# A graph layer's one-hot codes: the low digit from two 16-bit operations, slot one-hots from three comparisons

## The chip, the core and the metric

The kernel runs on one core of a Trainium2 chip. The metric is the device time of one execution in microseconds. A core has five engines that run side by side and wait for each other by semaphores: TensorE (PE; its weight loads are shown as PEld), VectorE (DVE), ScalarE (ACT), GpSimd (POOL) and SyncE (SP). Here POOL and SP issue nearly all DMAs.

## What is computed

One layer of a graph network on 6250 nodes of 128 features, with 200000 edges sorted by destination:

```python
h = jnp.maximum(_layernorm(x, axis=-1), 0.0)
msg = jnp.einsum('ed,fd->ef', h[src], W_msg)
agg = segment_sum(msg, dst) / jnp.maximum(deg, 1.0)[:, None]
out = jax.nn.relu(jnp.einsum('nd,fd->nf', h, W_self) + b_self + agg)
y = x + (out - mu) * jax.lax.rsqrt(var + 1e-5) * gamma + beta
```

`deg` is the number of edges that end in a node, `mu` and `var` are the mean and variance of a row of `out`.

## The kernel before

**Tiling.** The edges lie in 1600 chunks of 125 (`EC`), the destinations in 3125 windows of two nodes (`WIN`). A *step* is one chunk with one window that it touches; `G` = 120 steps make a *group*, and there are 40 groups (`NG`), the last one short. No edge's features are gathered. For each step the kernel counts, by matmuls of one-hot matrices, how often each of the 6250 sources (49 tiles of 128) has an edge to each of the window's two nodes; the counts, as a matrix of 128 x 240 per tile, are then multiplied with the node features.

**A chunk's row.** In the beginning VectorE and ScalarE make, for each chunk, a row of 313 float32 words (`ROW`): 125 destinations and three planes of 16-bit values: a source's high digit (0 to 7) and low digit (0 to 15) within its tile of 128 nodes, and its tile's number over 64 (`packed_h`, `pack_parts` at L699, the activations at L519 to L528). ScalarE stores the first rows (`chunk_head`, L534), GpSimd gathers those of groups 0 and 1 from there (L428, L429); then SyncE stores all rows (`chunk_rows`, L349). Behind that in SyncE's queue are the store of the flags `cont_rows`, the loads of the two weight matrices, and, when `cont_rows` has landed, the load of `same_win`, which tells whether a step goes on with the window of the step before. The rows of group g+2 are gathered when the tables of group g are done (`edge_rows`, L407).

**A group.** ScalarE turns destinations into `codes` (1 or 2 for the edges of the step's two nodes, `make_slots`). TensorE turns the planes by matmuls with an identity (`turn`, L985): the tables high digit, low digit, tile plus code, and code, in PSUM; ScalarE copies them, each value twice, into `tabs` (L457). VectorE then makes, once per group, the slot one-hots (L888, two comparisons of the code), the high digit's one-hot (L860) and the low digit's (L862, an fp8 byte per value; two bytes are later read as one 16-bit word), and in six batches of 20 steps (`onehots`, L868) the product of the two digits' one-hots, `oh_pairs` (L874), read as fp8, and the one-hot of tile and slot, `oh_cell` (L877). A batch feeds two units of TensorE's work, so a group has twelve units (`PPG`).

TensorE's unit u (`group`, L1064) is ten counts matmuls (L1011), for u >= 1 followed by a share of the products of the group before (L1021, 98 full-size matmuls in eleven shares, h as a high and a low float16 part). After unit 2 it does the degree counts (`count_degs`, L1025) and `turn` of the next group. Unit u's counts wait for its batch's one-hots, and for ScalarE's copy of the counts two units earlier (`slab`, L586). VectorE's degree scan (L828), which stands behind its third batch, waits for `count_degs`. Four batches of one-hots fit in the ring, so VectorE can be ahead by that much.

**Beside the counting.** From group 3 to 15 TensorE also does the product with W_self (L1051, L1059, L1061). From group 18 on, finished rows are read back and normalized: for an output batch of four tiles, VectorE adds the self part (L809), in the next group takes statistics (L635, L638) and shifts (L648, L649); in the group after that ScalarE normalizes one tile behind each of four units (L503), and VectorE multiplies by gamma and adds x and beta (L816, L818). Ten batches are done in this way, the rest at the end.

The order on each engine is written out by hand in `group` of the engine's block. The lines that matter here:

```python
v.tensor_tensor(low_oh[:, :, :].rearrange("p s (c e) -> p s c e", e=2),
                iota_low[...], tabs[:, par, 1, :, :]..., ALU.is_equal, saturate=False).then_inc(halves_ready, 1)
```

Of the kernel before, what the change touches and what calls it, by code (L numbers as in the profile page):

```python
# [20 lines left out]
def build_layer(nc, x, src, dst, w_msg, w_self, b_self, gamma, beta, out):  # L21
    N, D = x.shape
    E = src.shape[0]
    NP = 128
# [28 lines left out]
    ROW = EC + -(-3 * EC // 2)  # L53
# [6 lines left out]
    assert N == NWIN * WIN and 0 < RT < NP and EC * NCH == E and CP * CI == NCH and CI % 2 == 0  # L60
# [37 lines left out]
    low_oh = sb("low_oh", [EC, G, LOW], F8)  # L98
# [19 lines left out]
    packed_end = overlay(1, 0, CI * ROW * 4)[0:CP].rearrange("p (i w) -> p i w", i=CI)[:, :, 5 * EC:2 * ROW]
    packed_h = overlay(1, 0, CI * ROW * 4)[0:CP].rearrange("p (i w) -> p i w", i=CI)[:, :, 2 * EC:5 * EC].rearrange("p i (c e) -> p i c e", c=3)
# [11 lines left out]
    slot_oh = sb("slot_oh", [EC, WIN, G], F16)  # L131
# [25 lines left out]
    iota_low = sb("iota_low", [EC, LOW], F16)  # L157
# [15 lines left out]
    slot_sel = sb("slot_sel", [EC, WIN, WIN], F16)  # L173
    slot_src = sb("slot_src", [EC, WIN, WIN], F32)
# [45 lines left out]
    lows_i = sem("lows_i")  # L220
    packed_low = sem("packed_low")
# [12 lines left out]
    rows_padded = sem("rows_padded")  # L234
# [89 lines left out]
    with nc.Block() as block:  # L324
# [3 lines left out]
        def _(sp):  # L328
# [19 lines left out]
            sp.wait_ge(rows_padded, 1)  # L348
# [41 lines left out]
        def _(gp):  # L390
# [5 lines left out]
            nc.gpsimd.iota(slot_src[:, :, :], [[1, WIN], [-1, WIN]], base=0, channel_multiplier=0, allow_small_or_imprecise_dtypes=True).then_inc(iotas, 1)  # L396
            nc.gpsimd.iota(iota_low[:, :], [[1, LOW]], base=0, channel_multiplier=0, allow_small_or_imprecise_dtypes=True).then_inc(iotas, 1)
# [44 lines left out]
        def _(act):  # L442
# [77 lines left out]
            for h in range(2):  # L520
# [12 lines left out]
            act.wait_ge(rows_padded, 1)  # L533
# [91 lines left out]
        def _(v):  # L625
# [31 lines left out]
            v.memset(packed_end, 0.0).then_inc(rows_padded, 1)  # L657
# [8 lines left out]
            v.tensor_scalar(slot_sel[:, :, :], slot_src[:, :, :], 0.0, None, ALU.is_equal)  # L666
# [461 lines left out]
```

## Time and profile before

| | us |
|---|---|
| median of 3 runs (lowest to highest) | 809.79 (808.57 to 810.03) |
| profiled execution | 809.62 |
| its span, first to last instruction | 807.8 |
| TensorE busy | 712.4 (88%) |
| VectorE busy | 716.0 (89%) |
| ScalarE busy | 603.2 (75%) |
| GpSimd busy | 180.4 (22%) |

How to read it: the busy times are sums over stages that differ, so they tell little of what a single stage waits for. A matmul's end is modelled, and matmuls overlap: their pace is read from their starts. Where an engine idled, the profile names the instruction that ended the idle time.

### The profile page before, as it was taken

The page shows a single profiled execution, that of the slowest core. Times are in us where ns is not written, and L with a number is a line of the kernel's source. Part 1 is how long each engine was busy: PE and PEld are TensorE (multiplying, and loading weights), DVE is VectorE, ACT ScalarE, POOL GpSimd, SP SyncE. Part 2 cuts the span into 40 slices and gives each one's busy share as a digit, 9 for nine tenths or more (in the row PEclk, how much of TensorE's full clock was granted, in tenths as well). Part 3 has the DMA queues.
Part 4 walks back from the last instruction along what each step waited for, and adds up shares of the span by engine and source line. Part 5 has one row for each costly group of instructions (what it writes and reads, how often), then busy time and mean ns, then how long its engine had stood idle before and what let it go on. Part 6 is the DMA issues. An engine that isn't in the chain of part 4 may idle for free.

```text
span 807.8 us, 21924 instructions
## 1 busy us (share of the span) xinstructions
PE 712.4 (88%) x9331; PEld 651.1 (81%) x9331; DVE 716.0 (89%) x1222; ACT 603.2 (75%) x859; POOL 180.4 (22%) x94
## 2 busy tenths in 40 slices
PE   1233599999999999999999999999999999999991
PEld 1132499999999999999999898888989988989881
DVE  6894599888888888889999999999999999999946
ACT  4477477777777777777788887878878878888741
POOL 1110012333333333332232211222123122120010
PEclk9975699999999999999999999999999999999996
DMA  8580000000000000000010110101010101001002
GB/s 221 145 250 0 8 7 12 12 12 12 15 12 13 13 13 13 13 13 21 13 31 26 34 40 15 39 18 41 14 40 22 40 14 45 27 28 32 21 11 69
DMA packets 30939, 28.82 MB, mean 36 GB/s; under 512 B 2428, under 2 KB 28013, under 8 KB 30601
## 3 DMA queue, kind: packets, MB, share of 16 engines
q1 hardware_dynamic: 26974, 17.91, 7.8%
q0 software_dynamic: 3840, 9.22, 4.0%
q8 instruction: 74, 1.21, 0.6%
q10 hardware_dynamic: 30, 0.30, 0.2%
q14 instruction: 21, 0.17, 0.1%
HBM read 15.50 MB, written 13.56 MB: 36 GB/s over the span
## 4 chain that ended last, share of the span: by engine, by line
PE 50%; DVE 32%; ACT 11%; issue 5%; DMA 1%; SPq 0%; POOLq 0%; DVEq 0%
PE p_main L1021 27%; PE p_cnt L1011 16%; DVE oh_cell L877 10%; ACT slab L586 6%; DVE oh_pairs L874 5%; DVE low_oh L862 5%; DVE high_oh L860 3%; DVE stats L635 2%; PE p_misc L1061 2%; ACT o_in L503 2%; PE p_main L1042 1%; ACT tabs L457 1%; DVE mv L638 1%; DVE sums L840 1%; DMA h_f<-in_dst 1%
## 5 line engine op out<-in xcount | busy, mean ns | idle before, releaser
L586 ACT ACTIVATE slab<-p_cnt 128x980 f16<-128x980 f32 x473 | 464.2, 990 | 162.2 <-PE p_cnt L1011 156.4
L1021 PE MATMUL p_main<-slab,h_hi 128*128 128x240 f16 (+1 forms) x1960 | 424.7, 265 | 0.8 <-ACT rows L513 0.8
L1021 PE MATMUL p_main<-slab,h_lo 128*128 128x240 f16 (+1 forms) x1960 | 424.4, 265 | 0.0
L1011 PE MATMUL p_cnt<-oh_cell,oh_pairs 125*128 125x98 f16 x4730 | 291.5, 210 | 52.6 <-DVE oh_cell L877 51.9
L1011 PEld LDWEIGHTS p_cnt<-oh_cell,oh_pairs 125*128 125x128 fp8e4 x4730 | 256.9, 99 | 68.9 <-DVE oh_cell L877 61.4
L877 DVE TENSOR_TENSOR oh_cell<-iota_cell,tabs 125x1960 f16<-125x1960 f16 (+1 forms) x237 | 276.0, 1164 | 0.0
L1021 PEld LDWEIGHTS p_main<-slab,h_hi 128*128 128x128 f16 x1960 | 191.3, 98 | 9.6 <-issue 1.0
L1021 PEld LDWEIGHTS p_main<-slab,h_lo 128*128 128x128 f16 x1960 | 191.2, 98 | 8.4
L874 DVE TENSOR_TENSOR oh_pairs<-high_oh,low_oh 125x1280 uint16<-125x1280 uint16 (+1 forms) x237 | 191.3, 807 | 0.0
L407 POOL DMA_INDIRECT edge_rows<-chunk_rows,chunk_of x38 | 117.9, 3103 | 289.0 <-ACT tabs L457 242.9
L415 POOL DMA_INDIRECT agg_rows<-rows,row_of x40 | 58.1, 1453 | 306.8 <-ACT rows L513 306.8
L862 DVE TENSOR_TENSOR low_oh<-iota_low,tabs 125x1920 fp8e4<-125x1920 f16 x40 | 85.8, 2144 | 0.0
L828 DVE TENSOR_TENSOR_SCAN deg_scan<-same_win,deg_scan,p_degs 2x120 f32<-2x120 f16 x39 | 17.5, 449 | 38.7 <-PE p_degs L1030 38.5
L860 DVE TENSOR_TENSOR high_oh<-iota_high,tabs 125x1920 uint16<-125x1920 f16 x40 | 45.8, 1145 | 0.0
L457 ACT ACTIVATE tabs<-p_misc 125x960 f16<-125x960 f32 x40 | 38.5, 961 | 0.2 <-PE p_misc L998 0.2
L840 DVE TENSOR_TENSOR_SCAN sums<-same_win,sums,p_main 128x120 f32<-128x120 f16 (+1 forms) x78 | 30.9, 432 | 0.0
L1042 PE MATMUL p_main<-wm_t,sums 128*120 128x128 f32 (+1 forms) x160 | 25.2, 281 | 6.2 <-DVE sums L840 6.2
L513 ACT ACTIVATE rows<-p_main,deg_inv 120x128 f32<-120x128 f32 (+1 forms) x80 | 24.7, 365 | 5.1 <-PE p_main L1042 5.1
L1042 PEld LDWEIGHTS p_main<-wm_t,sums 128*120 128x120 f32 (+1 forms) x160 | 21.0, 189 | 6.7 <-DVE sums L840 6.5
L766 DVE TENSOR_TENSOR h_lo<-h_f,h_hi 128x1280 f16<-128x1280 f32 (+1 forms) x5 | 7.3, 1460 | 20.4 <-ACT h_hi L474 20.4
L467 ACT ACTIVATE h_f<-x_f,shift,rstd 128x128 f32<-128x128 f32 x49 | 20.7, 484 | 0.5 <-DVE shift L649 0.5
L503 ACT ACTIVATE o_in<-o_in,shift,rstd 128x128 f32<-128x128 f32 x40 | 19.7, 493 | 0.0
(149 smaller groups left out, 374.0 us busy)
## 6 DMA issues: line engine op xcount, KB each, us to landing
agg_rows<-zero_row SPq DMA_DIRECT2D x1, 3072.0 KB
x_f<-in_x SPq DMA_DIRECT2D x4, 640.0 KB, 11.2
o_in<-agg_rows SPq DMA_DIRECT2D x10, 256.0 KB, 2.9
out<-o_in SPq DMA_DIRECT2D x10, 256.0 KB, 3.2
chunk_rows<-slab SPq DMA_DIRECT2D x1, 1956.2 KB
same_win<-cont_rows SPq DMA_DIRECT2D x1, 1200.0 KB, 6.6
h_f<-in_dst SPq DMA_DIRECT2D x1, 781.2 KB
slab<-in_src SPq DMA_DIRECT2D x2, 390.6 KB
```

What stands on the lines that cost most here:

```text
L407: gp.indirect_dma_start(out=edge_rows[:, g % 2, :], out_offset=None, in_=chunk_rows if rows is None else rows, in_offset=bass.IndirectOffs ...
L415: gp.indirect_dma_start(out=agg_rows, out_offset=bass.IndirectOffsetOnAxis(ap=row_of[0:steps, g:g + 1], axis=0), in_=rows[0:steps, g % 2, ...
L457: act.activation(tabs[:, g % 2, :, :, :], p_tabs.unsqueeze(3).to_broadcast([EC, 4, G, 2]), ACT.Copy).then_inc(tabs_ready, 1)
L586: act.activation(slab[:, par, :, u * PS * WIN:(u + 1) * PS * WIN].rearrange("p t (b c) -> p b t c", b=2), p_cnt[:, u % 2, :, 0:US * MC].re ...
L840: last = v.tensor_tensor_scan(sums[:, par, c], same_win[:, g * G:g * G + steps], p_main[:, par, c], 0.0 if g == 0 else sums[:, 1 - par, NC ...
L860: v.tensor_tensor(high_oh[:, :, :, :], iota_high[:, :, :].unsqueeze(1).to_broadcast([EC, G, HIGH, 2]), tabs[:, par, 0, :, :].unsqueeze(2). ...
L862: v.tensor_tensor(low_oh[:, :, :].rearrange("p s (c e) -> p s c e", e=2), iota_low[:, :].rearrange("p (c e) -> p c e", e=2).unsqueeze(1).t ...
L874: v.tensor_tensor(oh_pairs[:, r, 0:steps, :].rearrange("p s (a b) -> p s a b", a=HIGH), high_oh[:, k, :, :].rearrange("p s a e -> p (s a) ...
L877: v.tensor_tensor(oh_cell[:, r, 0:steps, :].rearrange("p s (c e) -> p s c e", e=2), iota_cell[:, :].rearrange("p (c e) -> p c e", e=2).uns ...
L1011: mm = pe.matmul(o, oh_part[:, r, k, :], oh_cell[:, r, k, :].rearrange("p (t r) -> p t r", r=WIN), start=(s == 0), stop=(s == US - 1), ski ...
L1021: mm = pe.matmul(p_main[:, par, 0:cols], (h_hi, h_lo)[part][:, a, :], slab[:, par, a, 0:cols], start=(m == 0), stop=(m == 2 * NT - 1))
L1042: mm = pe.matmul(p_rows[0:steps, g % 2, q, :], sums[:, g % 2, q:steps * WIN:WIN], wm_t[:, :], start=True, stop=True)
```

## The change

The low digit's fp8 one-hot (120 steps x 16 values per edge, one operation) is replaced by two operations on 120 x 8 values. The low digit is split into its half (0 to 7) and its parity. One comparison gives the one-hot of the half in float16 (`low_eq`); a product with a plane that holds, for each edge, 0x0038 for an even and 0x3800 for an odd digit (the fp8 byte for 1.0 in the low or high byte) gives the 16-bit words `low_pairs`, which `oh_pairs` takes as before. The comparison for the high digit stands between the two.

The plane of byte values is made from a fourth plane of the chunk rows, the parity: `turn` multiplies it with an identity scaled by 0x3800 - 0x0038 and adds 0x0038 by a matmul of one row of that value with a row of ones. For the fourth plane the rows grow to 375 words, ScalarE makes the halves of the sources (two more activations), and VectorE subtracts them (two more operations). The fourth table was the code by itself; the slot one-hots now come from the third, tile plus code, by three comparisons "at least 1, 2, 3", and `count_degs` takes their differences with three matmuls and a selector of 1 and -1 (`slot_sel`). A few constants are added, and the clearing of the row's last word falls away.

```diff
-    ROW = EC + -(-3 * EC // 2)
+    PLANES = 4
+    ROW = EC + PLANES * EC // 2
...
             sp.wait_ge(packed_low, 2)
-            sp.wait_ge(rows_padded, 1)
+            sp.wait_ge(packed_odd, 2)
             sp.dma_start(rows_packed, packed[:, :, :]).then_inc(chunks_stored, 16)
...
                 act.activation(low_i[:, i, :], src_in[:, i, :], ACT.Copy, scale=1.0 / LOW, bias=-(LOW - 1) / 2.0 / LOW).then_inc(lows_i, 1)
+                act.activation(half_i[:, i, :], src_in[:, i, :], ACT.Copy, scale=0.5, bias=-0.25).then_inc(halves_i, 1)
...
-            v.tensor_scalar(slot_sel[:, :, :], slot_src[:, :, :], 0.0, None, ALU.is_equal)
+            v.tensor_scalar(slot_is[:, 0, :, :], slot_src[:, :, :], 0.0, None, ALU.is_equal)
+            own(v.tensor_scalar(slot_is[:, 1, :, :], slot_src[:, :, :], 1.0, None, ALU.is_equal))
+            v.tensor_tensor(slot_sel[:, :, :], slot_is[:, 0, :, :], slot_is[:, 1, :, :], ALU.subtract)
+            v.tensor_scalar(odd_ident[:, :], diff[0:G, 0:G], 0.0, float(ODD - EVEN), ALU.is_equal, ALU.mult)
+            v.memset(even_row[:, :], float(EVEN))
+            v.memset(ones_row[:, :], 1.0)
...
-                v.scalar_tensor_tensor(out=packed_h[:, i, 1, :], in0=low_i[:, i, :], scalar=-float(LOW), in1=src_in[:, i, :],
+                v.wait_ge(halves_i, h + 1)
+                v.scalar_tensor_tensor(out=packed_h[:, i, 1, :], in0=low_i[:, i, :], scalar=-float(LOW // 2), in1=half_i[:, i, :],
                                        op0=ALU.mult, op1=ALU.add).then_inc(packed_low, 1)
+                v.scalar_tensor_tensor(out=packed_h[:, i, 3, :], in0=half_i[:, i, :], scalar=-2.0, in1=src_in[:, i, :],
+                                       op0=ALU.mult, op1=ALU.add).then_inc(packed_odd, 1)
...
+                v.tensor_tensor(low_eq[:, :, :].rearrange("p s (c e) -> p s c e", e=2),
+                                iota_low[:, :].rearrange("p (c e) -> p c e", e=2).unsqueeze(1).to_broadcast([EC, G, LOW // 4, 2]),
+                                tabs[:, par, 1, :, :].unsqueeze(2).to_broadcast([EC, G, LOW // 4, 2]), ALU.is_equal).then_inc(low_eq_ready, 1)
                 v.tensor_tensor(high_oh[:, :, :, :], iota_high[:, :, :].unsqueeze(1).to_broadcast([EC, G, HIGH, 2]),
                                 tabs[:, par, 0, :, :].unsqueeze(2).to_broadcast([EC, G, HIGH, 2]), ALU.is_equal)
-                v.tensor_tensor(low_oh[:, :, :].rearrange("p s (c e) -> p s c e", e=2),
-                                iota_low[:, :].rearrange("p (c e) -> p c e", e=2).unsqueeze(1).to_broadcast([EC, G, LOW // 2, 2]),
-                                tabs[:, par, 1, :, :].unsqueeze(2).to_broadcast([EC, G, LOW // 2, 2]), ALU.is_equal, saturate=False).then_inc(halves_ready, 1)
-
...
+                v.wait_ge(low_eq_ready, g + 1)
+                v.tensor_tensor(low_pairs[:, :, :].rearrange("p s (c e) -> p s c e", e=2),
+                                low_eq[:, :, :].rearrange("p s (c e) -> p s c e", e=2),
+                                tabs[:, par, 3, :, :].unsqueeze(2).to_broadcast([EC, G, LOW // 4, 2]), ALU.mult).then_inc(halves_ready, 1)
...
-                for q in range(WIN):
-                    last = v.tensor_scalar(slot_oh[:, q, :], tabs[:, par, 3, :, 0], q + 1.0, None, ALU.is_equal)
+                for q in range(WIN + 1):
+                    last = v.tensor_scalar(slot_oh[:, q, :], tabs[:, par, 2, :, 0], q + 1.0, None, ALU.is_ge)
...
                 pe.matmul(p_tabs[:, 2, :], codes[:, :], ident16[:, :], start=False, stop=True)
-                pe.matmul(p_tabs[:, 3, :], codes[:, :], ident16[:, :], start=True, stop=True).then_inc(tabs_mm, 1)
+                pe.matmul(p_tabs[:, 3, :], halves[:, 3, :], odd_ident[:, :], start=True, stop=False)
+                pe.matmul(p_tabs[:, 3, :], even_row[:, :], ones_row[:, :], start=False, stop=True).then_inc(tabs_mm, 1)
...
-                for r in range(WIN):
-                    mm = pe.matmul(p_deg, slot_sel[:, r, :], slot_oh[:, r, :], start=(r == 0), stop=(r == WIN - 1))
+                for q in range(WIN + 1):
+                    mm = pe.matmul(p_deg, slot_sel[:, q, :], slot_oh[:, q, :], start=(q == 0), stop=(q == WIN))
```

## Rows read from the trace of the kernel before

**Rows 1.** The chain of work that ended last, by line, shares of the span.

```profile
PE p_main L1021 27%; PE p_cnt L1011 16%; DVE oh_cell L877 10%; ACT slab L586 6%; DVE oh_pairs L874 5%; DVE low_oh L862 5%; DVE high_oh L860 3%; DVE stats L635 2%; PE p_misc L1061 2%; ACT o_in L503 2%; PE p_main L1042 1%; ACT tabs L457 1%; DVE mv L638 1%; DVE sums L840 1%; DMA h_f<-in_dst 1%
```

**Rows 2.** Windows: length, then busy us (count) of PE, PEld, DVE, ACT, POOL.

```profile
109.06:419.94 310.88, 310.88 (x4085) 285.84 (x4083) 273.70 (x369) 244.69 (x341) 97.77 (x33) 1.00 0.05 14
419.94:770.38 350.44, 341.07 (x4602) 312.89 (x4599) 345.69 (x558) 287.27 (x396) 70.17 (x39) 1.00 0.10 29
...
386.18:403.06 16.88, 16.88 (x233) 15.73 (x231) 15.68 (x22) 13.50 (x18) 5.03 (x2) 1.00 0.06 16
454.74:472.00 17.26, 17.09 (x230) 15.63 (x231) 17.16 (x33) 13.60 (x18) 1.95 (x2) 1.00 0.06 16
472.00:489.98 17.98, 17.09 (x231) 15.64 (x231) 17.67 (x25) 15.29 (x22) 3.89 (x3) 1.00 0.16 45
```

**Rows 3.** Timeline of PE (start, length, engine, line): the first counts of group 23.

```profile
489.98 0.40 PE L1011 MATMUL p_cnt<-oh_cell,oh_pairs 125*128 125x98 f16 x5 [0.89 <-DVE oh_cell L877]
```

**Rows 4.** Groups of instructions by line (count | busy us, mean ns | idle us before).

```profile
L874 DVE TENSOR_TENSOR oh_pairs<-high_oh,low_oh 125x1280 uint16<-125x1280 uint16 (+1 forms) x237 | 191.3, 807 | 0.0
L862 DVE TENSOR_TENSOR low_oh<-iota_low,tabs 125x1920 fp8e4<-125x1920 f16 x40 | 85.8, 2144 | 0.0
L860 DVE TENSOR_TENSOR high_oh<-iota_high,tabs 125x1920 uint16<-125x1920 f16 x40 | 45.8, 1145 | 0.0
L888 DVE TENSOR_SCALAR slot_oh<-tabs 125x120 f16<-125x120 f16 x80 | 13.5, 207 | 0.0
L524 ACT ACTIVATE h_hi<-slab 100x1000 int32<-100x1000 int32 x2 | 2.0, 1020 | 0.0
```

**Rows 5.** Timeline of DVE in group 22, a long one.

```profile
481.26 0.69 DVE L816 TENSOR_TENSOR o_in<-o_in,gamma_bc 128x512 f32<-128x512 f32 x1 [0.26 <-ACT o_in L503]
...
484.75 1.15 DVE L860 TENSOR_TENSOR high_oh<-iota_high,tabs 125x1920 uint16<-125x1920 f16 x1
485.82 2.15 DVE L862 TENSOR_TENSOR low_oh<-iota_low,tabs 125x1920 fp8e4<-125x1920 f16 x1
```

**Rows 6.** Timeline of PE around a matmul of 3 partitions, in group 13.

```profile
311.93 0.27 PE L1021 MATMUL p_main<-slab,h_hi 128*128 128x240 f16 x1
312.13 0.28 PE L1059 MATMUL p_misc<-bias,ones_bf 3*128 3x256 bf16 x1
312.34 0.38 PE L1061 MATMUL p_misc<-ws_t,h_t 128*128 128x128 f32 x1
```

**Rows 7.** Timeline of PE in group 22: the degree counts, the turn, the counts after it.

```profile
475.30 0.27 PE L1030 MATMUL p_degs<-slot_oh,slot_sel 125*2 125x120 f16 x2
475.50 0.27 PE L994 MATMUL p_misc<-ident,edge_rows 120*125 120x120 f16 x1
...
475.78 0.22 PE L998 MATMUL p_misc<-ident,codes 120*125 120x120 f16 x1
475.83 0.61 PE L1011 MATMUL p_cnt<-oh_cell,oh_pairs 125*128 125x98 f16 x10
```

**Rows 8.** Timeline of ACT in group 22: the copy of unit 3's counts.

```profile
476.49 0.99 ACT L586 ACTIVATE slab<-p_cnt 128x980 f16<-128x980 f32 x1
```

**Rows 9.** The chain that ended last, in order of time: start, us, what.

```profile
18.21 1.11 DVE slab L705
```

**Rows 10.** Timeline of DVE in the beginning.

```profile
8.38 0.17 DVE L677 TENSOR_SCALAR ends_f<-h_f 100x16 f32<-100x16 int32 x1 [4.19 <-DMA h_f<-in_dst]
...
51.25 0.39 DVE L828 TENSOR_TENSOR_SCAN deg_scan<-same_win,p_degs 2x120 f32<-2x120 f16 x1
```

**Rows 11.** Timeline of SP's queue in the beginning: start, issue time, transfer.

```profile
29.92 0.28 SPq L349 DMA_DIRECT2D chunk_rows<-slab  x1
...
43.44 0.33 SPq L355 DMA_DIRECT2D same_win<-cont_rows  x1
```

**Rows 12.** DMA issues: out<-in, queue, count, KB, us from issue to landing.

```profile
same_win<-cont_rows SPq DMA_DIRECT2D x1, 1200.0 KB, 6.6
...
chunk_head<-slab ACTq DMA_DIRECT2D x1, 293.4 KB, 4.7
```

More of the change, by code:

```diff
@@ L59, in build_layer @@
     SLOT_STEP = 64
-    assert N == NWIN * WIN and 0 < RT < NP and EC * NCH == E and CP * CI == NCH and CI % 2 == 0
+    EVEN = 0x38
+    ODD = EVEN << 8
+    assert N == NWIN * WIN and 0 < RT < NP and EC * NCH == E and PLANES * EC % 2 == 0 and CP * CI == NCH and CI % 2 == 0
     assert MC * US <= 512 and G % PS == 0 and PPG % BP == 0 and NCOL <= PCOL and 1 < LP < PPG and NT <= SLOT_STEP
@@ L97, in build_layer @@
     high_oh = sb("high_oh", [EC, G, HIGH, 2], U16)
-    low_oh = sb("low_oh", [EC, G, LOW], F8)
+    low_eq = sb("low_eq", [EC, G, LOW // 2], F16)
+    low_pairs = sb("low_pairs", [EC, G, LOW // 2], U16)
     oh_cell = sb("oh_cell", [EC, RING, BS, MC], F16)
@@ L115, in build_layer @@
     tile_i = edges(1, I32)
+    half_i = h_lo[0:CP].rearrange("p t d -> p (t d)").bitcast(I32)[:, 0:CI * EC].rearrange("p (i e) -> p i e", i=CI)
     low_i = h_hi[0:CP].rearrange("p t d -> p (t d)").bitcast(I32)[:, 0:CI * EC].rearrange("p (i e) -> p i e", i=CI)
     packed = overlay(1, 0, CI * ROW * 4)[0:CP].bitcast(F32).rearrange("p (i w) -> p i w", i=CI)
[L118 to L119 removed]
+    packed_h = overlay(1, 0, CI * ROW * 4)[0:CP].rearrange("p (i w) -> p i w", i=CI)[:, :, 2 * EC:2 * ROW].rearrange("p i (c e) -> p i c e", c=PLANES)
     oh_k = oh_cell[0:CP].rearrange("p r s c -> p (r s c)")[:, 0:CI * G].rearrange("p (i k) -> p i k", i=CI)
@@ L130, in build_layer @@
     row_of = sb("row_of", [G, NG], U32)
-    slot_oh = sb("slot_oh", [EC, WIN, G], F16)
+    slot_oh = sb("slot_oh", [EC, WIN + 1, G], F16)
     deg_scan = sb("deg_scan", [WIN, 2, G], F32)
@@ L156, in build_layer @@
     ones = sb("ones", [128, 128], F32)
-    iota_low = sb("iota_low", [EC, LOW], F16)
+    iota_low = sb("iota_low", [EC, LOW // 2], F16)
     iota_high = sb("iota_high", [EC, HIGH, 2], F16)
@@ L172, in build_layer @@
     cell_src = sb("cell_src", [EC, MC], F32)
-    slot_sel = sb("slot_sel", [EC, WIN, WIN], F16)
-    slot_src = sb("slot_src", [EC, WIN, WIN], F32)
+    slot_sel = sb("slot_sel", [EC, WIN + 1, WIN], F16)
+    slot_src = sb("slot_src", [EC, WIN + 1, WIN], F32)
+    slot_is = sb("slot_is", [EC, 2, WIN + 1, WIN], F32)
+    odd_ident = sb("odd_ident", [G, G], F16)
+    even_row = sb("even_row", [1, EC], F16)
+    ones_row = sb("ones_row", [1, G], F16)
     before_last = sb("before_last", [CP, 1], I32)
@@ L220, in build_layer @@
     lows_i = sem("lows_i")
+    halves_i = sem("halves_i")
+    packed_odd = sem("packed_odd")
+    low_eq_ready = sem("low_eq_ready")
     packed_low = sem("packed_low")
@@ L532, in _ @@
             act.wait_ge(packed_low, 2)
-            act.wait_ge(rows_padded, 1)
+            act.wait_ge(packed_odd, 2)
             act.dma_start(head_packed, packed[0:FCP, :, :]).then_inc(head_stored, 16)
@@ L992, in turn @@
                     pe.wait_ge(self_copied, min(2 * (g - 1 - SELF_FROM), len(self_batches)))
-                halves = edge_halves[:, g % 2, 2 * EC:5 * EC].rearrange("p (c e) -> p c e", c=3)
+                halves = edge_halves[:, g % 2, 2 * EC:2 * ROW].rearrange("p (c e) -> p c e", c=PLANES)
                 pe.matmul(p_tabs[:, 0, :], halves[:, 0, :], ident16[:, :], start=True, stop=True)
```

7 lines of the change are left out of this document (2 added, 5 removed).

## Prediction

> **What bounds the kernel now.** I read the chain of work that ended last first [rows 1]. It names TensorE's products (L1021) and counts (L1011) for 43% and VectorE's one-hots (L877, L874, L862, L860) for some 23%, so no one engine is the bound. The windows tell the stages apart [rows 2]. From 109.06 us, where the counts of group 2 begin, to 419.94 (17 groups, 2 to 18) TensorE is busy without a gap and VectorE idles 37 us of 311: TensorE is the bound. From 419.94 to 770.38 (20 groups, 19 to 38) VectorE is busy 345.69 of 350.44 us and TensorE idles 9.4.
>
> The single groups give the prices [rows 2]. Group 17, from its first counts matmul to the next group's, takes 16.88 us with TensorE never idle: that is TensorE's own work for a group with no self product in it. (Groups 4 to 15 carry self products and take longer, also without a gap.) In the second stretch there are short groups of 17.26 (eight of them, such as 21) and long ones of 17.98 (nine, such as 22; two of these took 17.93), and three of 16.9. TensorE is busy 17.09 of either, so it idles 0.17 in a short and 0.89 in a long one, and that idle time ends with VectorE's oh_cell (L877) [rows 2, 3]. A long group holds the scaling of an output batch (L816, L818) and adds a batch (L809); a short one holds the batch's statistics. So in the second stretch VectorE can be sped up to the point where TensorE's 16.88 is the limit, 0.4 to 1.1 us away, and in the first stretch it can't gain anything.
>
> **VectorE, per group.** Removed: L862, 1920 elements to fp8 in 2144 ns; less the 0.08 by which neighbours overlap (L862 starts 1.07 after L860, which takes 1.15), so 2.07 from start to start [rows 4, 5]. Added: two operations of 960 elements with 16-bit operands throughout. L860 (1920 elements, f16 to uint16) took 1145 and L874 (1280, uint16) 807 [rows 4], which is 0.53 ns per element and 0.13 us besides, so 0.64 us for 960, and 0.57 from start to start. Two make 1.14: the gain is 0.93. The second waits for the first, but L860, 1.07 from start to start, stands between, so that the wait is over by then; nothing but the group's own one-hots is queued behind it. The upper bound is a product f16 to uint16 that runs as L862 does, 1.14 us (rival B). The third slot comparison costs 0.13: one takes 207 ns and overlaps its neighbour as the others do [rows 4]. Net **-0.80 us per group**.
>
> **TensorE, per group.** count_degs gets a third matmul of the shape of L1030: I take the step from one full-size neighbour to the next, L998 to L1011, +0.05 [rows 7]. turn gets even_row by ones_row, a stationary operand of one partition, in place of a second product with codes; the number of full-height ones stays. How such a matmul fits into the stream is seen where the trace has small ones. L1059 (3 partitions) starts 0.20 after a product whose successors otherwise follow at 0.10, and L1061 starts 0.21 after it, though its 256 columns take no more than the 240 of a product and some 0.01 [rows 6]. From the first of the two L1030 (2 columns of weights) to L994 are 0.20, where two full-size neighbours take 0.11 [rows 7]. Waits for semaphores are not the reason: L1011 behind L998 waits for one-hots as well, and starts after 0.05. So going into a small shape costs about 0.10 and coming out 0.09, beside 0.05 for the 120 columns: I take **0.24** for the new matmul, with 0.06 (the price of a neighbour) and 0.30 as the ends. With the slot matmul TensorE's group grows by 0.29 (0.11 to 0.35).
>
> The Trainium skill, on its page TensorEngine Tiling (Array Packing), section Tiling Modes, says that a change of the tiling mode drains the TensorE. By that rule the new matmul pays on both sides as L1059 does, and the sum is the one below; the trace agrees, with 0.10 and 0.10 around L1059. Its page TensorE: Matmul & The Clock Gate, section Why this matters for your kernels, says instead that a single matmul of 32 rows takes the same time as one of 128; by that sentence it would cost what its neighbours do, which is rival A.
>
> **First stretch.** Nothing hides 0.29 on a bound engine: 17 x 0.29 = **+4.9 us**. VectorE's 0.80 becomes idle time.
>
> **Second stretch.** A short group's first oh_cell was ready 17.2 us after the group's start; now 16.4. TensorE needs 16.88 + 0.29 = 17.17 and ends last: 17.26 becomes 17.17, eight times, **-0.8**. In a long group it is otherwise. VectorE comes into it with a lead, but loses it at the degree scan, which waits for L1030 on TensorE, 3.6 us into the group. Then L816 waits for ScalarE's last L503 (idle 0.26 us) [rows 5], and ScalarE works back to back from the third batch of counts of the group on: at 476.49, without idle time before it, it takes up slab 3 [rows 8], whose counts follow the turn and end at 476.44 [rows 7]. So L816 can't start earlier for a faster VectorE, and starts 0.29 later, since the slots and the turn before those counts are longer. Behind L816 stand the last one-hots, the slots and the digits: 0.80 less. A long group goes from 17.98 to 17.98 - 0.80 + 0.29 = 17.47, nine times, with 17.93 before for two: **-4.5**. The three of 16.9, held by TensorE, get 0.29 each: **+0.9**. Both engines now lie within 0.3 of each other.
>
> **The beginning.** pack_parts issues two more operations like L705, each 1.11 us on the chain [rows 9]: +2.22 for all that follows. ScalarE's two new activations, of 1.0 us as L524 [rows 4], lengthen its row from four to six of these, and end before VectorE, at its own six of 1.11, asks for them: nothing (2 us if VectorE waited out both). The five new small constant operations, at most 0.2 each, lie in VectorE's 4.19 us of waiting for the destinations [rows 10]: nothing, or 1 us without that cover. Chunk rows grow from 1252 to 1500 bytes, by 20%. The head's store took 4.7 us from issue to landing [rows 12]; I add 0.5 for it and the two gathers behind it. On SP's queue chunk_rows is issued at 29.92 when these have landed, and cont_rows and the weights' loads behind it; same_win is issued only at 43.44, when cont_rows has landed, and lands 6.6 later, at 50.1 [rows 11, 12]. The store takes about 12 us of that (estimate: all but 1.5 for cont_rows itself); 20% more bytes cost between nothing, if the number of its descriptors sets the pace, and 2.4, in proportion; I take 1.9, nearer to the proportion, as it moves 2 MB in rows that grow. So same_win lands at 50.1 + 2.2 + 0.5 + 1.9 = 54.7. VectorE's first degree scan, at 51.25 without idle time before it [rows 10], would come at 51.25 + 2.2 - 0.8 and now waits until 54.7: +3.5. This waits in VectorE's queue ahead of batch 3 of group 0, whose counts, slabs and normalized tiles follow it. Group 1's digits give back 0.8, its longer turn costs 0.3: **+3.0** at group 2 (1.2 where same_win is not last; 3.8 with the upper ends).
>
> The edge gathers of later groups have more bytes, but are issued two groups ahead: nothing, since ScalarE's wait for them shows in no row. The last group has no turn, so +0.1 for its slot matmul.
>
> **Sum**: 3.0 + 4.9 - 0.8 - 4.5 + 0.9 + 0.1 = +3.6 us. The profiled execution took 809.62 (span 807.8 and 1.8 around it), which is within 0.02% of the median of the runs, 809.79. So **813.2 us**.
>
> **Rivals.**
> A, faster: the one-partition matmul costs what its neighbours cost, 0.06. Then TensorE's group grows by 0.11, and in the sum, which is -7.4 (2.8 of beginning and end, -10.2 of the second stretch) + 38 x (growth of a group), 38 groups of 0.11 leave -3.2: 806.4 us. The point from which it decides is a growth of 0.195, a matmul of 0.145. For it: no row shows one partition beside 120. Against it: three small shapes, all with the gap.
> B, slower still: the product f16 to uint16 runs at L862's rate, +0.50 on VectorE. Short groups stay with TensorE (16.9), long ones take it all (9 x 0.5), and so do the first two groups (1.0): 818.7. Against it: L860 writes uint16 from f16 at the fast rate, and L874 multiplies at it.
> C: same_win is not late, and the beginning costs 2.2 - 1.6 + 0.6 = 1.2: 811.4.
> D: ScalarE's chain does not bind the long groups (it is 0.26 of idle time only): they come to TensorE's 17.17, 9 x 0.29 less: 810.6, which is no change that can be told.
>
> **How the numbers follow.** A measurement here tells 0.2% (1.6 us) from no change. Main case 0.54, with 811 to 816 as its own range; A 0.17; B 0.08; C 0.11; D 0.10. Slower by over 0.2%: nearly all of the main case and B, most of C, little of D: 0.68. Within 0.2%: most of D and what is left of the main case and C: 0.16. Faster: A, 0.16. The range reaches from A's time, 806.4, to 817.0; B and the lower half of A are outside.
>
> **What would show it.** In the changed kernel's timeline the one-partition matmul should start about 0.15 after its neighbour and the counts 0.15 after it; 0.06 and 0.05 would be A. Group 17 should take 17.17, and the groups with self products 0.29 more than before. The two new VectorE operations should show some 640 ns each; 1.1 for the second is B. Long groups should take 17.5 with L816 still waiting for ScalarE; short ones 17.2 with no gap on TensorE. Group 0's degree scan should show idle time before it that ends with a DMA, and group 2 should begin at about 112. I would be wrong above all if the matmul is cheap, or if the long groups shrink to TensorE's time.

## The result and the profile after

| | before | after |
|---|---|---|
| median of 4 runs each, us | 809.29 | 815.79 |
| lowest to highest | 808.57 to 810.03 | 815.19 to 816.33 |
| profiled execution (span) | 809.62 (807.8) | 816.33 (814.5) |
| TensorE busy | 712.4 | 725.3 |
| VectorE busy | 716.0 | 687.7 |

After to before is 1.008, with an interval of 1.0063 to 1.0098: the changed kernel is slower by 6.5 us. VectorE was relieved of 28 us, and TensorE took on 13.

The chain of work that ended last, by line, shares of the span:

```profile
PE p_main L1043 39%; PE p_cnt L1033 23%; DVE oh_cell L898 3%; ACT slab L598 3%; DVE oh_pairs L895 2%; PE p_misc L1083 2%; DMA cont_rows<-cont_t 2%; PE p_main L1064 2%; ACT o_in L514 1%; PE p_degs L1052 1%; ACT tabs L468 1%; PE p_misc L1015 1%; PE p_misc L1020 1%; DVE o_in L835 1%; DMA h_f<-in_dst 1%
```

The products and counts, 43% of the chain in [rows 1], are 62% here. The one-hots have nearly left it, and the new matmul (L1020) and a wait for the flags `cont_rows` are in it.

Windows by stage and for groups 17, 22 (long) and 23 (short). The columns are those of [rows 2]; the last three, in all windows, are TensorE's granted clock as a share of full speed, the busy share of the DMA engines, and GB/s:

```profile
113.02:429.80 316.78, 316.78 (x4119) 289.58 (x4117) 258.89 (x401) 244.73 (x341) 95.09 (x33) 1.00 0.06 16
429.80:776.96 347.16, 346.39 (x4643) 318.11 (x4641) 330.58 (x598) 287.04 (x396) 75.38 (x38) 1.00 0.11 31
395.35:412.57 17.22, 17.22 (x234) 15.95 (x232) 14.87 (x24) 13.51 (x18) 8.11 (x2) 1.00 0.06 18
481.77:499.25 17.48, 17.39 (x235) 15.86 (x232) 16.07 (x26) 15.56 (x23) 3.93 (x2) 1.00 0.16 47
499.25:516.52 17.27, 17.27 (x233) 15.94 (x234) 17.17 (x36) 13.32 (x19) 4.53 (x2) 1.00 0.07 17
```

By this view TensorE is now busy without a gap in both stretches but for 0.8 us. By stages, against [rows 2], the spans differ so:

| stage | predicted | measured |
|---|---|---|
| beginning, to group 2 (109.06, now 113.02) | +3.0 | +3.96 |
| first stretch (310.88, now 316.78) | +4.9 | +5.90 |
| second stretch (350.44, now 347.16) | -4.4 | -3.28 |
| tail | +0.1 | +0.12 |
| sum | +3.6 | +6.70 |

TensorE's timeline in group 22, from the end of the turn to the counts after it (compare [rows 7]):

```profile
485.49 0.22 PE L1018 MATMUL p_misc<-ident,codes 120*125 120x120 f16 x1
485.55 0.22 PE L1019 MATMUL p_misc<-odd_ident,edge_rows 120*125 120x120 f16 x1
485.70 0.26 PE L1020 MATMUL p_misc<-ones_row,even_row 1*125 1x120 f16 x1
485.89 0.62 PE L1033 MATMUL p_cnt<-oh_cell,oh_pairs 125*128 125x98 f16 x10
```

Full-height neighbours follow each other at 0.06. The one-partition matmul starts 0.15 after the one before it, and the counts 0.19 after it: 0.34 where [rows 7] has 0.05 from L998 to L1011. So it adds 0.29.

VectorE's new operations, in the groups by line (mean ns of one behind the busy time), and the scaling of the batch in group 22, in its timeline:

```profile
L885 DVE TENSOR_TENSOR low_pairs<-low_eq,tabs 125x960 uint16<-125x960 f16 x40 | 25.9, 648 | 0.0
L879 DVE TENSOR_TENSOR low_eq<-iota_low,tabs 125x960 f16<-125x960 f16 x40 | 25.9, 647 | 0.0
```

```profile
491.32 0.69 DVE L835 TENSOR_TENSOR o_in<-o_in,gamma_bc 128x512 f32<-128x512 f32 x1 [0.55 <-ACT o_in L514]
```

The beginning, in SyncE's queue (compare [rows 11]) and in VectorE's timeline (compare [rows 10]):

```profile
32.66 0.29 SPq L360 DMA_DIRECT2D chunk_rows<-slab  x1
...
48.60 0.33 SPq L366 DMA_DIRECT2D same_win<-cont_rows  x1
```

```profile
55.34 0.39 DVE L847 TENSOR_TENSOR_SCAN deg_scan<-same_win,p_degs 2x120 f32<-2x120 f16 x1 [1.95 <-DMA same_win<-cont_rows]
```

The large store is issued 2.74 later, the load of `same_win` 5.16 later, and the first scan, which now waits for it, comes 4.09 later.

### The profile page after: what moved, and what is told of

Read it like the earlier page. It is cut to its first block, busy times and chain, and to the rows that moved or that the text cites. A ratio compares the mean times of both kernels' runs of the same rounds, so it can differ in the third digit from the quotient of the medians.

```text
span 814.5 us, 22172 instructions
## 1 busy us (share of the span) xinstructions
PE 725.3 (89%) x9411; PEld 661.3 (81%) x9411; DVE 687.7 (84%) x1308; ACT 605.1 (74%) x861; POOL 182.7 (22%) x94
## 4 chain that ended last, share of the span: by engine, by line
PE 71%; DVE 12%; ACT 7%; DMA 6%; issue 4%; SPq 0%; POOL 0%; POOLq 0%; DVEq 0%; ACTq 0%
PE p_main L1043 39%; PE p_cnt L1033 23%; DVE oh_cell L898 3%; ACT slab L598 3%; DVE oh_pairs L895 2%; PE p_misc L1083 2%; DMA cont_rows<-cont_t 2%; PE p_main L1064 2%; ACT o_in L514 1%; PE p_degs L1052 1%; ACT tabs L468 1%; PE p_misc L1015 1%; PE p_misc L1020 1%; DVE o_in L835 1%; DMA h_f<-in_dst 1%
## 5 line engine op out<-in xcount | busy, mean ns | idle before, releaser
L895 DVE TENSOR_TENSOR oh_pairs<-high_oh,low_pairs 125x1280 uint16<-125x1280 uint16 (+1 forms) x237 | 191.5, 808 | 0.0
L418 POOL DMA_INDIRECT edge_rows<-chunk_rows,chunk_of x38 | 121.3, 3192 | 295.2 <-ACT tabs L468 245.8
L885 DVE TENSOR_TENSOR low_pairs<-low_eq,tabs 125x960 uint16<-125x960 f16 x40 | 25.9, 648 | 0.0
L879 DVE TENSOR_TENSOR low_eq<-iota_low,tabs 125x960 f16<-125x960 f16 x40 | 25.9, 647 | 0.0
```

The costliest lines, as they stand in the source:

```text
L418: gp.indirect_dma_start(out=edge_rows[:, g % 2, :], out_offset=None, in_=chunk_rows if rows is None else rows, in_offset=bass.IndirectOffs ...
L879: v.tensor_tensor(low_eq[:, :, :].rearrange("p s (c e) -> p s c e", e=2), iota_low[:, :].rearrange("p (c e) -> p c e", e=2).unsqueeze(1).t ...
L895: v.tensor_tensor(oh_pairs[:, r, 0:steps, :].rearrange("p s (a b) -> p s a b", a=HIGH), high_oh[:, k, :, :].rearrange("p s a e -> p (s a) ...
```

## Experiments

Each gives the median with its ratio to the kernel before (interval in brackets). Windows have the columns of [rows 2].

**1. The even byte value from a full-height operand.** In the changed kernel:

```diff
-pe.matmul(p_tabs[:, 3, :], even_row[:, :], ones_row[:, :], start=False, stop=True)
+pe.matmul(p_tabs[:, 3, :], even_all[:, :], ident16[:, :], start=False, stop=True)
```

> The changed kernel, with the byte value of even digits added by a matmul of full height (120 partitions of that value by the identity) in place of the one-partition one; the tables are the same. Theory S (a matmul of a small shape drains TensorE when the stream goes into it and out of it, so that it costs 0.29 us in the changed kernel, a full-height one 0.06): group 17 takes 17.0 instead of 17.23 us, the 17 groups of the first stretch lose 4.0 us, the second stretch 4.7, the beginning 0.3; the time is 806.8. Rival N (any further matmul in the turn costs this, or the growth is that of the scaled identity or of the third slot matmul): group 17 stays at 17.2 and the time at 815.8.

808.28 us, 0.9984 [0.9972, 0.9996]. The turn's end in TensorE's timeline of group 22, and the windows of groups 17, 21 and 22:

```profile
479.31 0.22 PE L1017 MATMUL p_misc<-odd_ident,edge_rows 120*125 120x120 f16 x1
479.37 0.22 PE L1018 MATMUL p_misc<-ident,even_all 120*125 120x120 f16 x1
479.43 0.62 PE L1031 MATMUL p_cnt<-oh_cell,oh_pairs 125*128 125x98 f16 x10
```

```profile
390.29:407.28 16.99, 16.99 (x235) 15.83 (x233) 14.88 (x24) 13.50 (x18) 5.92 (x2) 1.00 0.07 18
458.49:475.53 17.04, 17.04 (x232) 15.84 (x233) 16.94 (x35) 13.35 (x19) 2.57 (x2) 1.00 0.06 17
475.53:492.77 17.24, 17.16 (x235) 15.75 (x232) 16.36 (x27) 15.55 (x23) 3.36 (x2) 1.00 0.16 48
```

The same sum, made with 120 rows in place of one, costs 0.06 in the stream: from the matmul before it to the counts behind it are two steps of 0.06, 0.12 in place of 0.34. Every kind of group falls by 0.23. That is 8.7 us over the 37 groups of the two stretches, of the 10.0 us by which the profiled span is shorter; 1.5 lie in the beginning and were not followed up. The profiled execution was the fastest of seven (806.32 to 809.89): by the medians the gain over the changed kernel is 7.5 us. The changed kernel's loss hangs on one matmul's shape.

**2 and 3. Only such a matmul, added to the kernel before.** A product of zeros into the fourth table, of one partition in the one and of 120 in the other:

```diff
-pe.matmul(p_tabs[:, 3, :], codes[:, :], ident16[:, :], start=True, stop=True)
+pe.matmul(p_tabs[:, 3, :], codes[:, :], ident16[:, :], start=True, stop=False)
+pe.matmul(p_tabs[:, 3, :], none_row[:, :], ones_row[:, :], start=False, stop=True)   # 2
+pe.matmul(p_tabs[:, 3, :], none_all[:, :], ident16[:, :], start=False, stop=True)    # 3
```

> The kernel before, with one matmul more in the turn: a row of zeros of one partition by a row of ones, added to the fourth table. Theory S: group 17 takes 17.17 instead of 16.88 us; 17 x 0.29 in the first stretch, 3 x 0.29 for the three groups TensorE holds, 9 x 0.29 for the long groups through ScalarE's later copies, 0 for the short ones, 0.3 in the beginning: 818.0. Rival N: the matmul is cheap and the growth came with the other edits: 16.93 for group 17 and 810 to 811.

> The kernel before, with one full-height matmul more in the turn (120 partitions of zeros by the identity, added to the fourth table). Theory S: 0.06 per group where TensorE is the bound, group 17 at 16.93 us, 811.0 in all. Rival N (any further matmul costs 0.29): group 17 at 17.17, 818.

One partition: 819.56 us, 1.0123. Full height: 811.86, 1.0032 [1.002, 1.0045]. Groups 17 and 22 with one partition, then group 17 at full height:

```profile
391.10:408.27 17.17, 17.17 (x234) 15.89 (x232) 15.68 (x22) 13.49 (x18) 8.64 (x2) 1.00 0.05 16
478.10:496.37 18.27, 17.39 (x233) 15.80 (x232) 17.67 (x25) 15.52 (x23) 4.39 (x3) 1.00 0.16 44
```

```profile
386.54:403.47 16.93, 16.93 (x234) 15.78 (x232) 15.68 (x22) 13.50 (x18) 4.92 (x2) 1.00 0.05 16
```

Against [rows 2] group 17 grows by 0.29 and by 0.05. Group 22, in which TensorE has 0.89 us of idle time, grows by 0.29 too: the longer turn is not swallowed by that gap. That is what the prediction said of the long groups. The two stretches grow by 8.6 us in run 2 and by 1.8 in run 3; what the times hold beyond that lies ahead of them and behind them, and was not followed up.

**4. A second one-partition matmul behind the first.** In the changed kernel:

```diff
-pe.matmul(p_tabs[:, 3, :], even_row[:, :], ones_row[:, :], start=False, stop=True)
+pe.matmul(p_tabs[:, 3, :], even_row[:, :], ones_row[:, :], start=False, stop=False)
+pe.matmul(p_tabs[:, 3, :], none_row[:, :], ones_row[:, :], start=False, stop=True)   # zeros
```

> The changed kernel, with a second one-partition matmul (zeros) right behind the first. Theory S: no change of shape stands between the two, so the second costs 0.05 to 0.06: group 17 at 17.28 us, 817.8 in all. Rival P (each one-partition matmul is slow by itself, by 0.29): group 17 at 17.5, 826.

818.85 us, 1.0111. TensorE's timeline in group 22, and group 17:

```profile
488.33 0.22 PE L1021 MATMUL p_misc<-odd_ident,edge_rows 120*125 120x120 f16 x1
488.48 0.26 PE L1022 MATMUL p_misc<-ones_row,even_row 1*125 1x120 f16 x1
488.58 0.22 PE L1023 MATMUL p_misc<-ones_row,none_row 1*125 1x120 f16 x1
488.73 0.62 PE L1036 MATMUL p_cnt<-oh_cell,oh_pairs 125*128 125x98 f16 x10
```

```profile
397.83:415.11 17.28, 17.28 (x235) 16.01 (x233) 14.88 (x24) 13.50 (x18) 5.35 (x2) 1.00 0.06 18
```

From the full-height matmul before them to the counts behind them, two narrow matmuls side by side take 0.40, and one takes 0.34; group 17 is at 17.28, 0.06 above the changed kernel. So the price is one of going in and coming out, not one of each narrow matmul. Of the 4.0 us by which the span is longer, 2.1 are in the two stretches; 1.6 lie in the beginning, where group 2 came later, and were not followed up.

**5. The flags ahead of everything.** In the changed kernel, the store of `cont_rows` and the load of `same_win` are issued before SyncE waits for the first gathers.

```diff
+sp.wait_ge(cont_turned, 1); sp.dma_start(cont_rows, cont_t[:, :])
+sp.wait_ge(cont_stored, 16); sp.dma_start(same_win[:, :], cont_rows...)
 sp.wait_ge(gathered[0], 16); sp.wait_ge(gathered[1], 16)
```

> The changed kernel, with the store of cont_rows and the load of same_win issued on SyncE's queue ahead of the store of the chunk rows instead of behind it. Theory L (same_win, late behind the longer rows, holds the first degree scan for 1.95 us, and all that follows): the scan shows no idle time before it that ends with a DMA, group 2 starts 1.5 to 2 us earlier, at 111 to 111.5, and the time is 813.8 to 814.3. Rival M (another wait takes its place, since VectorE soon waits for ScalarE's normalized tiles anyway): group 2 stays at 113 and the time at 815.8.

816.52 us, 1.009: no gain, where 1.5 to 2 us were expected. The scan waits no more, but the first gathers (`edge_rows` from `chunk_head`) now land 6.1 us after their issue, in place of 3.3, and ScalarE and VectorE wait for them. The DMA issues of the beginning, here and then in the changed kernel, and ScalarE's timeline here:

```profile
edge_rows<-chunk_head,chunk_of POOLq DMA_INDIRECT x2, 6.1
```

```profile
edge_rows<-chunk_head,chunk_of POOLq DMA_INDIRECT x2, 3.3
```

```profile
34.05 0.40 ACT L459 ACTIVATE slots_left<-edge_rows,slot_top 120x125 f32<-120x125 f32 x1 [3.46 <-DMA edge_rows<-chunk_head,chunk_of]
```

**6. The longer rows alone.** The kernel before with `ROW` of 375 words, and nothing else.

```diff
-    ROW = EC + -(-3 * EC // 2)
+    ROW = EC + 4 * EC // 2
```

> The kernel before with chunk rows of 375 words in place of 313, the added words unused: nothing but 20% more bytes in the stores and gathers. Theory L: same_win lands some 2.9 us later, at 53.0, VectorE's first degree scan waits 1.8 us for it, and the time is 811.1. Rival M: 809.3, the wait is taken up behind.

811.80 us, 1.003 [1.0018, 1.0043]. SyncE's queue, and the first scan:

```profile
30.98 0.29 SPq L349 DMA_DIRECT2D chunk_rows<-slab  x1
...
46.90 0.33 SPq L355 DMA_DIRECT2D same_win<-cont_rows  x1
```

```profile
53.89 0.39 DVE L828 TENSOR_TENSOR_SCAN deg_scan<-same_win,p_degs 2x120 f32<-2x120 f16 x1 [2.46 <-DMA same_win<-cont_rows]
```

From one issue to the other are 15.92 us, and 13.52 in [rows 11]: 20% more bytes in the store cost 2.40, the prediction's upper end.

**7. The scaling behind the last one-hots.** In the changed kernel, `scale_out` (L835, L837) moves behind the last batch of its group.

```diff
                             if g == OB_GROUP[j] + 4:
                                 out_shifts(j)
+                    if b == batches - 1:
+                        for j in range(STREAMED):
                             if g == OB_GROUP[j] + 5:
                                 scale_out(j)
-                    if b == batches - 1:
                         max_deg(g)
```

> The changed kernel, with VectorE's scaling of an output batch moved behind the last batch of one-hots of its group, one batch later. Theory C (ScalarE's chain of copies and normalized tiles holds the nine long groups at 17.47 us, through the wait of L835 for the last tile): the wait is over by then, long groups take TensorE's 17.22, and the time is 2.2 us less, 813.6. Rival V (VectorE's own work holds the long groups): they stay at 17.47, and the time at 815.8.

814.01 us, 1.0058. The whole second stretch, and group 22:

```profile
429.58:774.07 344.49, 344.49 (x4643) 319.03 (x4640) 329.75 (x598) 287.25 (x396) 94.53 (x38) 1.00 0.11 31
481.25:498.47 17.22, 17.22 (x235) 15.95 (x232) 16.01 (x26) 15.30 (x23) 6.01 (x2) 1.00 0.18 48
```

With ScalarE's last L514 no longer ahead of the last one-hots, the long groups come to TensorE's 17.22 and nothing idles; VectorE does the same work in group 22 as before the move (16.01 and 16.07 us busy). So it was ScalarE's chain that held them at 17.47. All 20 groups of the stretch now take 17.22 to 17.23, the short ones too.

**8. The kernel before with a selector of 128 columns.** The degree counts' weights have two columns; here they have 128, of which 126 are of no use.

```diff
-    slot_sel = sb("slot_sel", [EC, WIN, WIN], F16)
+    slot_sel = sb("slot_sel", [EC, WIN, 128], F16)
...
-mm = pe.matmul(p_deg, slot_sel[:, r, :], slot_oh[:, r, :], ...)
+mm = pe.matmul(p_degs[0:128, 0:G], slot_sel[:, r, :], slot_oh[:, r, :], ...)
```

> The kernel before, with the selector of the degree counts widened from 2 to 128 columns (the further ones are zero), so that this matmul has the full shape; same number of matmuls, same counts. Theory S (a small shape drains TensorE on either side): L994 follows the first of these two by 0.11 instead of 0.20 us, and the product before them is followed after 0.10 instead of 0.19; group 17 takes 16.69 instead of 16.88, the first stretch 3.2 us less, the whole 805.4. Rival N (the gaps there are waits for the slot one-hots, or belong to another place): group 17 stays at 16.88 and the time at 809.3.

804.25 us, 0.994 [0.9924, 0.9957]. TensorE's timeline in group 22, the line that [rows 7] leaves out behind L994 in the kernel before, and group 17 here:

```profile
471.13 0.27 PE L1021 MATMUL p_main<-slab,h_hi 128*128 128x240 f16 x1
471.23 0.27 PE L1030 MATMUL p_degs<-slot_oh,slot_sel 125*128 125x120 f16 x2
471.34 0.22 PE L994 MATMUL p_misc<-ident,edge_rows 120*125 120x120 f16 x1
471.40 0.22 PE L995 MATMUL p_misc<-ident,edge_rows 120*125 120x120 f16 x1
```

```profile
475.60 0.22 PE L995 MATMUL p_misc<-ident,edge_rows 120*125 120x120 f16 x1
```

```profile
382.77:399.41 16.64, 16.64 (x232) 15.79 (x230) 15.67 (x22) 13.51 (x18) 5.30 (x2) 1.00 0.06 16
```

From the first selector to the turn are 0.11, and 0.20 in [rows 7]; from L994 to L995 are 0.06 here and 0.10 there, so the price of coming out reaches one step further than the next matmul's start. With the step into the selector, 0.10 here and 0.19 to 0.20 in the kernel before, that makes up the 0.24 by which the group falls, to 0.01. A matmul of all partitions pays as well if its weights have few columns.

**9. The flags behind the gathers.** In the changed kernel, `cont_rows` first, then the wait for the gathers, then `same_win`, then the large store.

```diff
+sp.wait_ge(cont_turned, 1); sp.dma_start(cont_rows, cont_t[:, :])
 sp.wait_ge(gathered[0], 16); sp.wait_ge(gathered[1], 16)
+sp.wait_ge(cont_stored, 16); sp.dma_start(same_win[:, :], cont_rows...)
 ...
 sp.dma_start(rows_packed, packed[:, :, :])
```

> The changed kernel with SyncE's order at the start altered: the small store cont_rows goes out as soon as it is turned, then SyncE waits for the first two gathers, issues the load of same_win, and only then stores the large chunk_rows. Theory L (scan waits for same_win because its queue stands behind the larger store; the gathers of groups 0 and 1 are then not in its way, other than in the version that issued the load ahead of them): VectorE's idle time before the first scan goes from 1.95 us to nearly 0, the first counts matmul stays near 39.7, group 2 begins at 111.0 to 111.6 instead of 113.0, and the time is 813.8 to 814.4 us. Rival M (the load, of 128 copies of a row, is in the way of whatever else is moved then, and one wait is exchanged for another): group 2 begins at 113 or later and the time is 815.8 or more.

814.16 us, 1.006 [1.0047, 1.0074]. The first scan, and SyncE's queue:

```profile
53.11 0.39 DVE L847 TENSOR_TENSOR_SCAN deg_scan<-same_win,p_degs 2x120 f32<-2x120 f16 x1
```

```profile
24.75 0.28 SPq L354 DMA_DIRECT2D cont_rows<-cont_t  x1
32.77 0.35 SPq L358 DMA_DIRECT2D same_win<-cont_rows  x1
33.32 0.28 SPq L364 DMA_DIRECT2D chunk_rows<-slab  x1
```

No idle time before the scan, and group 2 begins at 109.98, only 0.92 later than in the kernel before. The other stretches are those of the changed kernel. The profiled span is 2.9 us shorter than the changed kernel's, the median 1.6.

**10 and 12. The edits together.** The changed kernel with the edits of 1, 7, 8 and 9; then the same with `add_self` (L828) one batch of one-hots later (12 alone):

```diff
                             join(g - 2)
+                    if b == min(4, batches - 1):
                         for j in range(STREAMED):
                             if g == OB_GROUP[j] + 3:
                                 add_self(j)
-                    if b == min(4, batches - 1):
```

> The changed kernel with four edits at once: the even byte value from a full-height operand instead of a one-partition row, the slot selector widened from 2 to 128 columns, scale_out moved behind the last batch of its group, and the same_win load ahead of the chunk_rows store but behind the first two gathers. Theory S (the price lies in the narrow shapes, and the four parts add up): group 17 takes 16.99 - 0.23 = 16.76 us, group 2 to group 19 takes about 308 us, the second stretch, without long groups, 20 x 16.8 = 336 us, group 2 begins at about 111, and the time is 111 + 308 + 336 + 37.5 + 1.8 = 794 us, 793 to 797. Rival B (with TensorE relieved, VectorE or ScalarE holds the groups at about the 17.0 us of the version with the full-height operand alone): group 17 stays at 16.95 or more, the second stretch at 340 or more, the time at 800 or more.

800.67 us, 0.9891 [0.9875, 0.9906]: faster than both kernels, but 6.7 us above what was expected. Group 17 (16.77) and the first stretch (308.92) are as expected, group 2 (109.87) comes earlier; the second stretch misses, with 342.25. Groups 17 and 22 in windows, VectorE's timeline in group 22, and GpSimd's issue of the scatter that this wait goes back to:

```profile
385.26:402.03 16.77, 16.77 (x235) 15.92 (x234) 14.88 (x24) 13.52 (x18) 5.11 (x2) 1.00 0.07 18
469.11:487.83 18.72, 17.08 (x235) 15.73 (x232) 16.54 (x27) 15.47 (x23) 4.25 (x3) 1.00 0.15 44
```

```profile
477.48 0.69 DVE L828 TENSOR_TENSOR o_in<-o_in,h_f 128x512 f32<-128x512 f32 x1 [1.87 <-DMA o_in<-agg_rows]
```

```profile
469.46 1.96 POOL L427 DMA_INDIRECT agg_rows<-rows,row_of  x1 [8.94 <-ACT rows L525]
```

Three long groups take 18.7, because VectorE waits at L828 for the reload of a batch, whose rows the scatter had to bring out first; that scatter landed 5.2 us after its issue here, and 2.6 to 3.5 in most groups.

> As the version with the four edits (800.7 us), and add_self, which adds the self part to a batch read back, one batch of one-hots later on VectorE (behind the fifth batch, not the fourth). In that version VectorE waits at add_self for the reload of the batch, 8.8 us in all, and three long groups take 18.7 us. Theory W (this wait is what kept it from the 794 us expected): the long groups all come to 16.8 to 17.0, the second stretch to 336 to 338 us instead of 342.25, the time to 794.5 to 797 us. Rival O (the long groups are held by something else, and add_self only shows the lag): three groups stay above 18 us, the second stretch at 342, the time at 800 or more.

793.63 us, 0.9801 [0.9788, 0.9815]. The second stretch, and group 22:

```profile
418.76:754.55 335.79, 335.65 (x4643) 317.28 (x4641) 328.66 (x597) 286.17 (x396) 84.80 (x38) 1.00 0.11 32
469.07:485.84 16.77, 16.77 (x235) 15.85 (x233) 16.46 (x27) 15.19 (x23) 7.14 (x2) 1.00 0.18 49
```

That wait was what had been missing: the second stretch is 6.5 us shorter than in run 10, and the time is the 794 expected of the four edits. Run 12 has as many late scatters as run 10, three that land after 5 us or just under; with the later `add_self` only one group (17.06 us) shows it.

**11. No narrow matmul left in the turn.** As 10, and two edits more. Plane 3 is stored as 1 or 256 (ScalarE makes 255 x source + 1, VectorE subtracts 510 x half), so that the identity times 0x0038 gives the byte value and the even operand falls away; and the two degree rows are turned as 128 rows.

```diff
-pe.transpose(p_degr, deg_scan[:, g % 2, :], ident[0:WIN, 0:WIN])
+pe.transpose(p_degs[0:G, 384:512], deg_scan[:, g % 2, :], ident[:, :])
```

> As the version with the four edits, and two more: plane 3 of the edge rows is stored as 1 or 256, so that one matmul by a scaled identity gives the byte value and the fifth turn is the last (no even operand at all; ScalarE has one more operation for each half of the edges at the start), and the two degree rows are turned as a full 128-row transpose. Theory S (each full-height matmul costs about 0.06 us, each narrow one 0.2 to 0.3): the group falls by another 0.06 for the matmul and 0 to 0.2 for the transpose, group 17 takes 16.5 to 16.7 us and the time is 2 to 8 us below that of the version with four edits, 787 to 794 us. Rival B (another engine holds the groups by now): both stay where the version with four edits is, within 1 us.

789.46 us, 0.9752 [0.9739, 0.9766], the fastest of all. Group 17:

```profile
384.47:401.03 16.56, 16.56 (x233) 15.91 (x231) 14.90 (x25) 13.51 (x18) 2.48 (x2) 1.00 0.06 18
```

Group 17 fell by 0.21 from run 10's 16.77. In TensorE's timelines the transpose of two rows and the counts behind it start 0.20 and 0.15 after their predecessors in run 10, the full one and the counts 0.10 and 0.11 here: 0.13 of the 0.21, and 0.06 is the matmul left out. Here the late scatters did not come, although `add_self` stands where it stood in 10; why, is open.

## Why the prediction was right, and where its sizes were off

**Direction and mechanism: right.** TensorE pays for the narrow matmul in every group, nothing hides that in the first stretch, and VectorE's gain is worth something in the long groups of the second alone. Runs 2 and 3 show the price without the rest of the change, run 1 the change without the price. The rule that a change of the tiling mode drains the TensorE (the Trainium skill, TensorEngine Tiling (Array Packing), section Tiling Modes) agrees with 0.34 against 0.12 for the two steps around the matmul; no run shows the drain itself. The sentence that a single matmul of 32 rows takes the time of one of 128 (the Trainium skill, TensorE: Matmul & The Clock Gate, section Why this matters for your kernels) can't be carried over to one row between full-height matmuls, by the same two numbers; no run here has 32 rows. Rival A is out.

**VectorE, -0.80 per group: right.** The two operations take 647 and 648 ns, where 640 was worked out; rival B is out. The short groups' share of it stays unused, nearly as foreseen: they are at 17.27 as before, and TensorE idles in them no more.

**TensorE, +0.29 per group: too small.** The step that failed is the size of the matmul's term. The prediction took 0.10 going in and 0.09 coming out from the shapes of 3 partitions and of two columns; one partition took 0.15 to its start and 0.19 to the next full-size start, 0.29 beside the neighbour, where 0.24 stood. Going in costs 0.09, where 0.10 was taken, and coming out some 0.14, where 0.09 was taken. The missing 0.05 stood in the kernel before, one step behind the one that the prediction read: L994 to L995 takes 0.10 behind the selector of two columns, and 0.06 behind that of 128 (run 8). With the slot matmul's 0.05 a group grows by 0.34 to 0.35, the prediction's upper end. That is +5.90 for 17 x 0.29 = 4.9.

**Second stretch, -4.4: too much.** The long groups went to 17.47 to 17.48, as worked out, and run 7 shows the reason given for it, ScalarE's chain, so rival D is out. The short ones stayed at 17.27 for 17.17, and the three others took 17.22 to 17.27: the same 0.05 to 0.06 too little on TensorE, and in the short ones 0.05 more. That is a wait for VectorE, too short to show as idle time in the profile. A short group follows a long one, in which the first one-hots came late, and its second batch is late as well. Its `oh_cell` in group 23, in VectorE's timeline, and the counts that need it, in TensorE's:

```profile
499.83 1.18 DVE L898 TENSOR_TENSOR oh_cell<-iota_cell,tabs 125x1960 f16<-125x1960 f16 x1
```

```profile
501.07 0.62 PE L1033 MATMUL p_cnt<-oh_cell,oh_pairs 125*128 125x98 f16 x10
```

The counts start 0.06 after the end of `oh_cell`, and 0.20 after the product before them, where group 17 has 0.16. In run 7, where no group ends in such a wait, the short ones take 17.22. In the kernel before every short group ended in a wait too, so that the long group behind it lost these 0.05; now it doesn't. So the long groups' 17.47 holds some luck: 0.05 too little for the matmul, and 0.05 that nobody had counted on the other side. Eight groups by 0.10 and three by 0.05 to 0.10 are 1.0 of the 1.1 us that are missing.

**Beginning, +3.0: too small.** The path was the right one. The store is issued 2.74 later (2.7 predicted). Its larger rows cost 2.4 and not 1.9 (run 6), the end that the prediction had for a price in proportion to the bytes, but did not take. Without the wait for `same_win` the beginning costs 0.92 (run 9), where rival C had 1.2; C's condition did not hold. From the first scan (+4.09) to the start of group 1 VectorE's 0.8 came back as worked out, and from there to group 2 0.66 were lost, not the 0.3 of a longer turn. TensorE's granted clock in group 1 goes between its two levels at other times than before; windows of the changed kernel, and the first of them in the kernel before:

```profile
102.75:107.49 4.74, 4.74 (x33) 3.61 (x31) 4.74 (x9) 1.98 (x2) 0.00 (x0) 0.50 0.00 0
107.49:113.02 5.53, 5.53 (x79) 5.32 (x76) 5.53 (x9) 3.71 (x4) 0.00 (x0) 1.00 0.01 3
```

```profile
102.75:107.49 4.74, 4.74 (x65) 4.57 (x64) 4.74 (x5) 3.51 (x4) 0.00 (x0) 1.00 0.02 3
```

In the changed kernel it is at 0.50 (1.2 GHz) in the first window, with 33 matmuls in 4.74 us where the kernel before has 65 at 1.00. It is at 1.00 (2.4 GHz) for the rest of the way from 5.53 us ahead of group 2; in the kernel before it was so from 102.75 on, 6.31 us ahead. Whether that is where the 0.36 us went was not tried.

**The sum.** The misses all go the same way: 1.0 in the first stretch, 1.1 in the second, 1.0 in the beginning make the 3.1 us between +3.6 and +6.7. The first and about half of the second go back to one number, the narrow matmul's price, which counts once per group; the rest of the second is the short groups' wait, and half of the third the larger store.

## What to carry to other kernels

Between full-size matmuls look for the narrow ones, in partitions or in columns of weights, and price them from start to start with their neighbours. Bringing an operand to full size with values of no use took out 0.23 us (one row), 0.24 (two columns) and, by its steps, some 0.13 (the transpose of two rows) in a group here, and on the engine that is the bound every such place counts once per group. Heights between 3 and 120 and widths between 2 and 120 were not tried. When an engine is relieved, see at once which wait of its neighbours is next (here a reload that had slack as long as groups took 17.2): four right edits gave 800.7, and one moved line gave the other 7 us.

## What was not expected of the hardware

- The selector of two columns with all 125 partitions costs 0.24 a group in the kernel before (run 8). The steps into it and out of it are 0.19 and 0.20 there, 0.10 and 0.11 with 128 columns, and the one behind that 0.10 and 0.06.
- A load of 128 copies of one row, issued 0.3 us ahead of two gathers, made them land 6.1 us after their issue and not 3.3 (run 5); issued behind them it cost nothing that shows (run 9).
- The same scatter of a group's rows took 1.0 to 2.0 us to issue, and landed 2.5 to 5.3 us after the start of its issue, in the second stretches of these kernels. Whether a reload had slack for the long ones decided 7 us (runs 10 and 12); what makes them long is open.
